# Scaling the weights in place for units 0 to 39 of a graph attention, and reordering a hand-written step table around it

## The chip, the cores and the metric

The kernel runs on one core of a Trainium2 chip. The metric is the device time in microseconds (us) of one execution, as the median of several runs. Five engines work side by side: TensorE (PE, with PEld for its weight loads), VectorE (DVE), ScalarE (ACT), GpSimd (POOL) and SyncE (SP), which only issues transfers here. They meet at semaphores.

## The reference

A decoder layer of three parts, each followed by a residual and a layer norm. In short:

```python
x = layernorm(x + attention(x, Wq, Wk, Wv, Wo))          # 4 batches of 256 rows, 32 heads of 8, causal
# graph attention: two layers per batch on ctx (256 nodes), 8 heads
def gat_layer(x, adj, W, a_self, a_neigh, b):
    feat = einsum('nf,hfo->hno', x, W)
    e = leaky_relu(attn_self[:, :, None] + attn_neigh[:, None, :], 0.2) + MASK_VAL * (1.0 - adj)
    alpha = softmax(e, axis=-1)                            # 8 heads x 256 x 256
    return elu(einsum('hnm,hmo->hno', alpha, feat) + b)
x = layernorm(x + gat(gat(ctx)))                           # adj is the x of the part before
x = layernorm(x + moe_ffn(x))                              # top 2 of 8 experts, 256 -> 1024 -> 256
```

## The kernel before

The program has three stretches. First (to about 110 us of the span) come projections, rotary tables and batch 0's attention. Then comes a stretch of 73 "steps" in which the graph attention of all batches runs, with the attention of batches 1 to 3 woven in. Last comes the expert stage, which the change does not touch.

**Units.** A graph layer is 8 units. A unit is two heads by 128 query rows, so its weights are a tile `es` of 128 x 2 x 256. There are 8 layers (`LAYERS`) and 64 units; layer L begins at step 8L. A unit n passes through the engines in this manner:

- PE `spread_n(j)` (L1490) broadcasts the neighbour term for two units into PSUM; ACT `fifth(j)` (L761) copies a fifth of it.
- DVE `mask_max(n)` (L1063, L1070) at step n makes the masked scores in `es` and their extreme. It waits for `fifth`.
- ACT `gexp(n)` (L767) at step n+1 takes the exponential in place and sums it.
- POOL `scale_p(n)` inverts the two sums (L635, a power) and multiplies the 128 x 128 identity by them (L638), which gives two diagonal matrices. They lie in `x2e` for n < `LATE` = 40, in `KS` from then on.
- PE `turn_p(n)` (L1500) at step n+3 multiplies `es` by the diagonal: this transposes and scales at once. ACT `pt_copy(n)` (L776) takes it out of PSUM. PE `agg` (L1511) sums the features.

**The attention woven in.** `S_STEP` places the scores (PE) with their maxima (`maxima`, DVE L976), which hand PSUM banks back to PE. `T_STEP` places the transposed scores with the exponentials (`exps`, ACT L751) and `values` (PE L1426). `NORM_STEP` places `normalise` (DVE L990, L991), two halves a batch. Behind a batch's second half PE runs the output projection `attn_proj` (L1444). At `OUT_STEP` DVE adds the residual and takes statistics (`attn_out`, L1014, L996, L1000); POOL takes the inverse root; DVE `attn_norm` (L1006, L1021) follows a step later, ahead of `mask_max`.

**The experts' first weights.** ACT `high_w1(e)` (L789) and DVE `low_w1(e)` (L959), two steps later, split each matrix. SP loads the next into the buffer that `low_w1` has freed (L483).

**Order.** Each engine has its own list of steps, written out in code: within a step an engine does its work strictly in the listed order, and a wait holds all that is behind it. The step tables say in which step a piece stands.

## Time and profile before

| | us |
|---|---|
| median of 3 runs | 598.52 (597.04 to 598.79) |
| the profiled execution | 597.33 |
| its span | 595.3 |
| PE busy | 460.8 |
| DVE busy | 395.1 |
| ACT busy | 321.7 |
| POOL busy | 227.6 |

The span is what the profiler covers; the profiled execution's own time is 2.0 us longer. Busy times overlap, so their shares say which engine has slack, not which one sets the end.

### The profile page before, as it was taken

How to read it: one execution, taken by the hardware profiler on the slowest of the kernel's cores; microseconds unless marked ns; L12 is line 12 of the kernel's file. 1: busy time of each engine (PE TensorE's matmuls, PEld its weight loads, DVE VectorE, ACT ScalarE, POOL GpSimd, SP SyncE). 2: the span in 40 equal slices, each digit the busy share in tenths (PEclk: the TensorE clock that was granted, in tenths of full speed). 3: DMA queues.
4: the chain of work that ended last, by engine and by line, in shares of the span. 5: the costliest groups of instructions: out<-in, count | busy, mean ns of one | idle time of the engine just before them, and what ended most of it. 6: DMA issues, size and time to landing. Idle time of an engine off the chain costs nothing.

```text
span 595.3 us, 13050 instructions
## 1 busy us (share of the span) xinstructions
PE 460.8 (77%) x4291; PEld 319.7 (54%) x4292; DVE 395.1 (66%) x1068; ACT 321.7 (54%) x800; POOL 227.6 (38%) x326
## 2 busy tenths in 40 slices
PE   8786877599667998778997768764159999999930
PEld 4432344246545555555656657543157878878820
DVE  4979546635689667897548888783836655655525
ACT  1311431277256997356874876873327566566524
POOL 7000000125256555254445859896501212212214
PEclk9958899599788999875998785798559999999985
DMA  8431200072002995900002900001656656656424
GB/s 240 112 89 50 51 3 1 20 189 69 24 19 50 261 297 156 303 5 3 2 2 74 347 5 21 16 2 43 219 175 240 255 212 240 249 210 246 169 82 156
DMA packets 42874, 73.00 MB, mean 123 GB/s; under 512 B 4788, under 2 KB 35332, under 8 KB 39492
## 3 DMA queue, kind: packets, MB, share of 16 engines
q1 hardware_dynamic: 40152, 66.68, 35.7%
q0 software_dynamic: 1872, 5.13, 2.4%
q10 hardware_dynamic: 804, 0.60, 0.3%
q8 instruction: 26, 0.43, 0.3%
q14 instruction: 20, 0.16, 0.1%
HBM read 30.49 MB, written 17.65 MB: 81 GB/s over the span
## 4 chain that ended last, share of the span: by engine, by line
PE 44%; DVE 21%; ACT 13%; POOL 8%; issue 6%; DMA 6%; SPq 1%; ACTq 1%; POOLq 0%; DVEq 0%
PE ps L1651 9%; DVE w L976 6%; PE ps L1500 6%; PE ps L1426 5%; PE ps L1664 5%; POOL KS L638 3%; ACT w L751 3%; PE ps L1666 2%; ACT work L767 2%; PE ps L1444 2%; DVE work L1063 2%; POOL grv L635 2%; PE ps L1511 2%; PE ps L1368 1%; PE ps L1357 1%
## 5 line engine op out<-in xcount | busy, mean ns | idle before, releaser
L635 POOL TENSOR_TENSOR grv<-psums,mone 128x2 f32<-128x2 f32 x64 | 58.6, 916 | 99.9 <-ACT work L767 99.8
L976 DVE TENSOR_REDUCE w<-ps 128x2 f32<-128x512 f32 (+1 forms) x96 | 63.5, 687 | 41.4 <-PE ps L1360 35.9
L883 ACT ACTIVATE work<-ps,b1T 128x128 f32<-128x128 f32 x184 | 52.0, 365 | 44.0 <-PE ps L1651 44.0
L751 ACT ACTIVATE w<-ps 128x512 f32<-128x512 f32 x96 | 54.0, 601 | 39.0 <-PE ps L1399 27.4
L1063 DVE SCALAR_TENSOR_TENSOR work<-ps,sself,work 128x256 f32<-128x256 f32 x128 | 55.6, 475 | 27.3 <-ACT work L761 27.0
L767 ACT ACTIVATE work<-work,mx 128x256 f32<-128x256 f32 x128 | 63.8, 505 | 3.8 <-DVE mx L1070 3.7
L776 ACT ACTIVATE work<-ps 128x512 f32<-128x512 f32 x64 | 38.3, 598 | 50.4 <-PE ps L1500 50.2
L1664 PE MATMUL ps<-w,work 128*128 x184 | 61.0, 379 | 0.2 <-DVE work L1243 0.2
L1243 DVE TENSOR_TENSOR work<-work 128x512 f16<-128x512 f32 x46 | 31.7, 692 | 43.4 <-ACT work L888 43.4
L638 POOL TENSOR_SCALAR x2e<-ident,grv 128x128 f32<-128x128 f32 x80 | 57.2, 726 | 3.9
L1500 PE MATMUL ps<-x2e,work 128*128 128x128 f32 x320 | 51.5, 312 | 2.5 <-POOL x2e L638 1.0
L1070 DVE CUSTOM_DVE_ANT_0 work<-work 128x256 f32<-128x256 f32 x128 | 49.9, 427 | 2.2
L1500 PEld LDWEIGHTS ps<-x2e,work 128*128 128x128 f32 x320 | 47.0, 222 | 6.8 <-issue 4.2
L1666 PE MATMUL ps<-w,work 128*128 x184 | 50.2, 273 | 0.0
L1426 PE MATMUL ps<-w 128*32 128x128 f32 (+1 forms) x1024 | 48.1, 331 | 1.4 <-DVE w L991 1.4
L1500 PE MATMUL ps<-KS,work 128*128 128x128 f32 x192 | 34.3, 338 | 15.2 <-POOL KS L638 14.1
L604 POOL TENSOR_SCALAR vare<-mv 128x2 f32<-128x2 f32 x12 | 2.8, 233 | 110.7 <-DVE mv L1000 110.7
L673 POOL CAST work<-selc 16x128 f16 x23 | 6.4, 280 | 98.9 <-DVE dest L1238 90.7
L1426 PEld LDWEIGHTS ps<-w 128*32 128x32 f32 x1024 | 29.5, 110 | 22.2 <-issue 6.9
L1500 PEld LDWEIGHTS ps<-KS,work 128*128 128x128 f32 x192 | 30.8, 244 | 18.4 <-POOL KS L638 16.7
L638 POOL TENSOR_SCALAR KS<-ident,grv 128x128 f32<-128x128 f32 x48 | 37.2, 786 | 2.4
L1651 PE MATMUL ps<-work,KS 128*128 128x128 f16 x576 | 36.1, 225 | 0.7 <-DMA KS<-w 0.7
(198 smaller groups left out, 983.6 us busy)
## 6 DMA issues: line engine op xcount, KB each, us to landing
w<-in_w SPq DMA_DIRECT2D x14, 1024.0 KB, 8.8
KS<-w SPq DMA_DIRECT2D x12, 1024.0 KB
work<-w SPq DMA_DIRECT2D x11, 1024.0 KB, 4.6
x_rows<-zero SPq DMA_DIRECT2D x8, 1161.0 KB, 11.6
work<-x_rows SPq DMA_DIRECT2D x23, 129.0 KB, 2.1
work<-in_w SPq DMA_DIRECT2D x2, 1024.0 KB, 5.5
w<-y_rows SPq DMA_DIRECT2D x8, 256.0 KB, 4.4
q_parts<-w SPq DMA_DIRECT2D x8, 192.0 KB, 2.8
```

The source lines that it names most:

```text
L635: nc.gpsimd.tensor_tensor(grv[:, n % 2, :], psums[:, n % RING, :], mone[:, :], ALU.pow).then_inc(recip_ready, 1)
L638: ins = nc.gpsimd.tensor_scalar(diag(n)[:, i, :], ident[:, :], grv[:, n % 2, i:i + 1], None, ALU.mult)
L751: nc.scalar.activation(PT[:, g % 2, u, :], ps[:, SB[k % 2], :], ACT.Exp, scale=SCALE).then_inc(t_free, 1)
L767: ins = nc.scalar.activation(es[:, n % RING, i, :], es[:, n % RING, i, :], ACT.Exp, scale=-1.0, bias=mx[:, n % RING, i:i + 1], accum_out=p ...
L883: ins = nc.scalar.activation(hid[:, P * f:P * f + P], ps[:, 2 + 2 * par + half, P * (f % 4):P * (f % 4) + P], ACT.Gelu_apprx_tanh, bias=b1 ...
L976: nc.vector.tensor_reduce(o, ps[:, s_bank(b, k), :].rearrange("p (h j) -> p h j", h=w), AX.X, ALU.max, negate=True).then_inc(s_free, 1)
L1063: ins = nc.vector.scalar_tensor_tensor(out=es[:, n % RING, i, :], in0=ps[:, EB[n // 2 % 2], S * i:S * i + S], scalar=sself[:, li % 2, it, ...
L1426: ins = nc.tensor.matmul(ps[32 * i:32 * i + 32, OB, S * part + P * kt:S * part + S], w, pt, start=(c == 0 and kt == 0 and part == 0), stop ...
L1500: ins = nc.tensor.matmul(ps[:, pb_bank("p", n), c0:c0 + 128], es[:, n % RING, i, 128 * jt:128 * jt + 128], diag(n)[:, i, :], start=True, s ...
L1651: ins = nc.tensor.matmul(ps[:, 2 + 2 * par + half, P * f:P * f + P], w[:, k, ws, c0:c0 + P], xp[:, par, k, xs, :], start=(k == 0 and xs == ...
L1664: nc.tensor.matmul(ps[:, 6 + par, :], gp[:, par, 0, k, :], w[:, at:at + 2 * D], start=(k == 0), stop=(k == 7), skip_group_check=True)
L1666: nc.tensor.matmul(ps[:, 6 + par, 0:D], gp[:, par, 1, k, :], w[:, at:at + D], start=False, stop=False, skip_group_check=True)
```

## The change

It has five parts.

1. For units below 40, POOL multiplies `es` itself (128 x 256 for each head, in place) by the inverse sums, and PE transposes it as it stands, against the identity. The diagonal stays for units 40 to 63.
2. POOL's wait for PE's turn of unit n-4 stands behind the power, and only from unit 44 on.
3. At the last step of a layer, PE's first broadcast for the next layer stands right behind `turn_p`, ahead of the scores and the sum. ACT's `fifth` for it moves ahead likewise.
4. Batches 1 and 3 are normalised one step earlier (5 and 37); the projection stays in steps 6, 24 and 38. `attn_out` stands ahead of the maxima of its step.
5. `low_w1` of matrices 1, 5 and 7 moves from steps 15, 23 and 31 to steps 16, 24 and 32.

```diff
-NORM_STEP = {(1, 0): 3, (1, 1): 6, (2, 0): 20, (2, 1): 24, (3, 0): 35, (3, 1): 38}
+NORM_STEP = {(1, 0): 3, (1, 1): 5, (2, 0): 20, (2, 1): 24, (3, 0): 35, (3, 1): 37}
+WO_STEP = {1: 6, 2: 24, 3: 38}
+W1_LOW_STEP = {k + LOW_AFTER + (k % 8 == 5): e for k, e in W1_STEP.items()}
...
                 pool.wait_ge(p_ready, n + 1)
                 wait(pool, p_scaled, n - 1)
-                wait(pool, pt_full, n - 3)
                 if n == LATE:
                     pool.wait_ge(t_full, B * HKV * SLOTS)
                 nc.gpsimd.tensor_tensor(grv[:, n % 2, :], psums[:, n % RING, :], mone[:, :], ALU.pow).then_inc(recip_ready, 1)
                 pool.wait_ge(recip_ready, n + 1)
+                if n >= LATE + 4:
+                    pool.wait_ge(pt_full, n - 3)
                 for i in range(2):
-                    ins = nc.gpsimd.tensor_scalar(diag(n)[:, i, :], ident[:, :], grv[:, n % 2, i:i + 1], None, ALU.mult)
+                    if n < LATE:
+                        ins = nc.gpsimd.tensor_scalar(es[:, n % RING, i, :], es[:, n % RING, i, :], grv[:, n % 2, i:i + 1], None, ALU.mult)
+                    else:
+                        ins = nc.gpsimd.tensor_scalar(diag[:, n % 4, i, :], ident[:, :], grv[:, n % 2, i:i + 1], None, ALU.mult)
...
-                    if r in (1, 3, 5) and k + 1 < UNITS:
+                    if r in (1, 3, 5, 7) and k + 1 < UNITS:
                         fifth((k + 1) // 2)
...
-                    if r == 7 and li + 1 < len(LAYERS):
-                        fifth((k + 1) // 2)
...
+                    for b in at_step(OUT_STEP, k):
+                        attn_out(b)
                     for b, g, u in at_step(S_STEP, k):
                         maxima(b, g, [u])
...
-                    for b in at_step(OUT_STEP, k):
-                        attn_out(b)
...
+                        if n < LATE:
+                            ins = nc.tensor.transpose(dst, src, ident[:, :])
+                        else:
+                            ins = nc.tensor.matmul(dst, src, diag[:, n % 4, i, :], start=True, stop=True)
...
                         turn_p(k - 3)
+                    if r == 7 and nxt < len(LAYERS):
+                        spread_n(4 * nxt)
...
-                    if r == 7 and nxt < len(LAYERS):
-                        spread_n(4 * nxt)
-                    for b, half in at_step(NORM_STEP, k):
-                        if half == 1:
-                            attn_proj(b)
+                    for b in at_step(WO_STEP, k):
+                        attn_proj(b)
```

How the instructions stand, at the three places that matter below. Line numbers of the changed kernel are one to six lower than those of before for the same work. First PE in step 7, from `turn_p(4)` on, before: the turn, three scores with their masks, the sum (32x256) and then the broadcasts for units 8 and 10 (nT, delta).

```order
L1500 MATMUL ps<-x2e,work 128x128 [waits pt_copied,p_scaled]
L1500 MATMUL ps<-x2e,work 128x128 x3
L1357 MATMUL ps<-ident_b,maskS 128x512 [waits s_free]
L1360 MATMUL ps<-KS,w 128x128 x4
L1365 MATMUL ps<-ident_b,maskS 128x2x128 [waits s_free]
L1368 MATMUL ps<-KS,w 128x256 x2
L1365 MATMUL ps<-ident_b,maskS 128x2x128 [waits s_free]
L1368 MATMUL ps<-KS,w 128x256 x2
L1511 MATMUL ps<-work 32x256 [waits feat_in,pt_copied]
L1511 MATMUL ps<-work 32x256 x7
L1490 MATMUL ps<-nT,delta 128x256 [waits slope_done,nT_read]
L1490 MATMUL ps<-nT,delta 128x256
```

The same place in the changed kernel.

```order
L1499 MATMUL ps<-ident,work 128x128 [waits pt_copied,p_scaled]
L1499 MATMUL ps<-ident,work 128x128 x3
L1487 MATMUL ps<-nT,delta 128x256 [waits slope_done,nT_read]
L1487 MATMUL ps<-nT,delta 128x256
L1354 MATMUL ps<-ident_b,maskS 128x512 [waits s_free]
L1357 MATMUL ps<-KS,w 128x128 x4
L1362 MATMUL ps<-ident_b,maskS 128x2x128 [waits s_free]
L1365 MATMUL ps<-KS,w 128x256 x2
L1362 MATMUL ps<-ident_b,maskS 128x2x128 [waits s_free]
L1365 MATMUL ps<-KS,w 128x256 x2
L1511 MATMUL ps<-work 32x256 [waits feat_in,pt_copied]
L1511 MATMUL ps<-work 32x256 x7
```

The turn is now against `ident`, and the first broadcast, L1487 in the new numbers, stands behind it and ahead of the scores; only the second is still behind the sum.

Second, DVE from the copy of the turned neighbour terms (nT) in step 7 to the norm at the head of step 8, before: three maxima, the residual (128x512) and its statistics, the norm.

```order
L1055 COPY nT<-ps 24x256 [waits nT_full]
L976 TENSOR_REDUCE w<-ps 128x4 [waits s_full]
L976 TENSOR_REDUCE w<-ps 128x2 [waits s_full] x2
L1014 TENSOR_TENSOR x<-ps,w 128x512 [waits x_in1_1,wo_ready]
L996 BN_STATS stats<-x 128x6 [waits dve_step]
L996 BN_STATS stats<-x 128x6
L1000 BN_AGGR mv<-stats 128x2 [waits dve_step]
L1000 BN_AGGR mv<-stats 128x2
L1006 TENSOR_SCALAR x<-x,mv,rstd 128x256 [waits rstd_ready]
L1006 TENSOR_SCALAR x<-x,mv,rstd 128x256
L1021 TENSOR_SCALAR work<-x 128x512 [waits x1_ready]
```

The same place in the changed kernel.

```order
L1052 COPY nT<-ps 24x256 [waits nT_full]
L1011 TENSOR_TENSOR x<-ps,w 128x512 [waits x_in1_1,wo_ready]
L993 BN_STATS stats<-x 128x6 [waits dve_step]
L993 BN_STATS stats<-x 128x6
L997 BN_AGGR mv<-stats 128x2 [waits dve_step]
L997 BN_AGGR mv<-stats 128x2
L973 TENSOR_REDUCE w<-ps 128x4 [waits s_full]
L973 TENSOR_REDUCE w<-ps 128x2 [waits s_full] x2
L1003 TENSOR_SCALAR x<-x,mv,rstd 128x256 [waits rstd_ready]
L1003 TENSOR_SCALAR x<-x,mv,rstd 128x256
L1018 TENSOR_SCALAR work<-x 128x512 [waits x1_ready]
```

The residual and its statistics now stand ahead of the maxima, so the maxima lie between the statistics and the norm that waits for POOL.

Third, POOL at unit 4, before: the power, two diagonals, and the next power.

```order
L635 TENSOR_TENSOR grv<-psums,mone 128x2 [waits p_scaled,p_ready]
L638 TENSOR_SCALAR x2e<-ident,grv 128x128 [waits recip_ready]
L638 TENSOR_SCALAR x2e<-ident,grv 128x128
L635 TENSOR_TENSOR grv<-psums,mone 128x2 [waits pt_full,p_scaled,p_ready]
L638 TENSOR_SCALAR x2e<-ident,grv 128x128 [waits recip_ready]
L638 TENSOR_SCALAR x2e<-ident,grv 128x128
```

And in the changed kernel.

```order
L629 TENSOR_TENSOR grv<-psums,mone 128x2 [waits p_scaled,p_ready]
L635 TENSOR_SCALAR work<-work,grv 128x256 [waits recip_ready]
L635 TENSOR_SCALAR work<-work,grv 128x256
L629 TENSOR_TENSOR grv<-psums,mone 128x2 [waits p_scaled,p_ready]
L635 TENSOR_SCALAR work<-work,grv 128x256 [waits recip_ready]
L635 TENSOR_SCALAR work<-work,grv 128x256
```

The wait for PE (pt_full) is gone, and each multiplication runs over 256 columns of `es` in place of 128 of the identity.

## Rows read from the trace of the kernel before

**Rows 1.** The page, chain that ended last by engine.

```profile
PE 44%; DVE 21%; ACT 13%; POOL 8%; issue 6%; DMA 6%; SPq 1%; ACTq 1%; POOLq 0%; DVEq 0%
```

**Rows 2.** Busy time of each engine in six windows of the step stretch.

```profile
110.00:150.00 40.00, 33.41 (x377) 17.92 (x375) 20.99 (x64) 24.44 (x61) 15.52 (x27) 0.88 0.42 106
150.00:193.00 43.00, 29.51 (x201) 22.37 (x202) 35.23 (x95) 21.55 (x54) 20.19 (x30) 0.82 0.11 27
193.00:231.00 38.00, 34.86 (x405) 22.76 (x404) 25.61 (x63) 36.04 (x80) 21.36 (x24) 0.98 0.93 264
231.00:281.00 50.00, 39.02 (x271) 27.39 (x268) 42.96 (x100) 23.76 (x59) 21.78 (x35) 0.76 0.37 107
281.00:313.00 32.00, 30.39 (x395) 19.70 (x388) 16.35 (x54) 25.11 (x66) 14.18 (x20) 1.00 0.01 3
355.00:411.00 56.00, 39.36 (x269) 30.79 (x269) 41.62 (x138) 41.23 (x107) 50.39 (x58) 0.79 0.05 18
```

Columns: window, length, busy us (instructions) of PE, PEld, DVE, ACT and POOL, granted TensorE clock (1.00 is 2.4 GHz, 0.50 is 1.2 GHz), DMA share, GB/s.

**Rows 3.** The chain by line, in windows 110:150, 150:193, 231:281 and 281:313.

```profile
by line: PE ps L1426 28.2%; PE ps L1399 7.5%; PE ps L1500 7.2%; PE ps L1404 7.2%; PE ps L1397 6.7%; ACT w L751 6.1%; PE ps L1406 4.9%; DVE w L976 4.8%; DMA w<-w 4.7%; SPq L467 4.4%; DVE w L990 4.2%; issue 3.9%; PE ps L1444 3.2%; DVE work L1
...
by line: DVE w L976 16.5%; PE ps L1500 13.9%; DVE work L1063 10.0%; PE ps L1444 8.8%; DVE work L1070 7.4%; issue 7.4%; DVE w L959 5.1%; DVE w L990 3.9%; PE ps L1470 3.4%; PE ps L1511 2.3%; PE ps L1357 2.0%; PE ps L1360 1.9%; DVE stats L996 
...
by line: DVE w L976 20.2%; PE ps L1500 13.6%; DVE w L959 8.8%; DVE work L1063 8.3%; DVE work L1070 6.3%; issue 4.9%; PE ps L1444 4.0%; DVE w L990 3.3%; PE ps L1357 3.3%; PE ps L1368 3.1%; PE ps L1426 2.9%; PE ps L1360 2.6%; PE ps L1365 2.1%
...
by line: PE ps L1426 22.2%; PE ps L1500 11.2%; ACT w L751 7.9%; issue 7.0%; ACT work L767 6.4%; PE ps L1399 6.1%; PE ps L1511 4.5%; PE ps L1404 4.3%; PE ps L1397 3.7%; PE ps L1490 3.4%; PE ps L1406 3.4%; ACT work L761 3.0%; DVE work L1063 2
```

**Rows 4.** Timeline of PE: two diagonal turns and one plain transpose.

```profile
168.07 2.07 PE L1500 MATMUL ps<-x2e,work 128*128 128x128 f32 x8
...
325.28 0.60 PE L1435 MATMUL ps<-ident,x2e 128*128 128x128 f32 x4
...
326.80 1.06 PE L1500 MATMUL ps<-x2e,work 128*128 128x128 f32 x8
```

Columns: start, duration, engine, line, operation, tiles, shape, count, and in brackets the idle time ahead with what ended it.

**Rows 5.** Groups of POOL's instructions with forms kept apart.

```profile
L638 POOL TENSOR_SCALAR x2e<-ident,grv 128x128 f32<-128x128 f32 x80 | 57.2, 726 | 3.9
...
L708 POOL TENSOR_TENSOR x2e<-x2e,w 128x512 f32<-128x512 f32 x2 | 2.3, 1173 | 1.2 <-ACT w L901 1.2
```

**Rows 6.** Timeline of DVE, steps 6 to 8.

```profile
149.79 1.75 DVE L990 RECIPROCAL w<-ps 128x256 f32<-128x256 f32 x1
...
157.81 1.98 DVE L976 TENSOR_REDUCE w<-ps 128x4 f32<-128x512 f32 x3 [4.02 <-PE ps L1360]
...
162.61 0.73 DVE L1006 TENSOR_SCALAR x<-x,mv,rstd 128x256 f32<-128x256 f32 x2 [1.15 <-POOL rstd L607]
...
163.84 0.88 DVE L1063 SCALAR_TENSOR_TENSOR work<-ps,sself,work 128x256 f32<-128x256 f32 x2
```

**Rows 7.** Timeline of PE, steps 6 and 7.

```profile
152.05 3.78 PE L1444 MATMUL ps<-w 128*128 128x256 f32 x8 [2.69 <-DVE w L991]
...
159.99 0.61 PE L1490 MATMUL ps<-nT,delta 128*128 128x256 bf16 x4
```

**Rows 8.** Timelines of PE and DVE, steps 38 and 40.

```profile
316.26 2.70 PE L1444 MATMUL ps<-w 128*128 128x256 f32 x8 [2.76 <-DVE w L991]
...
321.91 0.73 DVE L1006 TENSOR_SCALAR x<-x,mv,rstd 128x256 f32<-128x256 f32 x2 [1.15 <-POOL rstd L607]
```

**Rows 9.** Timeline of DVE, steps 16, 25 and 32.

```profile
197.55 0.88 DVE L1063 SCALAR_TENSOR_TENSOR work<-ps,sself,work 128x256 f32<-128x256 f32 x2 [2.39 <-ACT work L761]
...
246.81 2.57 DVE L976 TENSOR_REDUCE w<-ps 128x2 f32<-128x512 f32 x4 [1.37 <-PE ps L1368]
...
282.28 0.88 DVE L1063 SCALAR_TENSOR_TENSOR work<-ps,sself,work 128x256 f32<-128x256 f32 x2 [3.68 <-ACT work L761]
```

**Rows 10.** What PE's turn L1500 waited for (us, times); POOL's diagonals of unit 39.

```profile
  POOL x2e L638: 2.2, 2
...
324.55 1.44 POOL L638 TENSOR_SCALAR x2e<-ident,grv 128x128 f32<-128x128 f32 x2
```

**Rows 11.** SP's weight loads to landing; ACT's split of matrix 3.

```profile
DMA to landing us min/median/max: 6.0/7.3/18.4
...
207.25 1.94 ACT L789 ACTIVATE w<-w 128x2048 f16<-128x2048 f32 x1
```

More of the change, by code:

```diff
@@ L239, in decoder_layer @@
         x2T = KS[:, 0, :, :, :].rearrange("p a g n -> p (a g n)").bitcast(F32)[:, 0:2 * S].rearrange("p (a n) -> p a n", a=2)
-        late_diag = KS[:, 1].rearrange("p a g n -> p (a g n)").bitcast(F32).rearrange("p (r i c) -> p r i c", r=4, i=2)
-        def diag(n):
-            if n < LATE:
-                return x2e[:, 4 + n % 4, 0:D].rearrange("p (i c) -> p i c", i=2)
-            return late_diag[:, n % 4]
+        diag = KS[:, 1].rearrange("p a g n -> p (a g n)").bitcast(F32).rearrange("p (r i c) -> p r i c", r=4, i=2)
         W1now = [KS[:, :, :, :, :].rearrange("p b a g n -> p (b a g n)").bitcast(F16), work[:, 6144:8192].bitcast(F16)]
@@ L1110, in steps @@
                         normalise(b, half)
-                    for b in at_step(OUT_STEP, k):
-                        attn_out(b)
                     if k == OUT_STEP[2] + 2:
                         attn_norm(2)
-                    if k - LOW_AFTER in W1_STEP:
-                        low_w1(W1_STEP[k - LOW_AFTER])
+                    if k in W1_LOW_STEP:
+                        low_w1(W1_LOW_STEP[k])
                     if k - LOW_AFTER in W2_STEP:
@@ L1499, in turn_p @@
                         c0 = 256 * i + 128 * jt
-                        ins = nc.tensor.matmul(ps[:, pb_bank("p", n), c0:c0 + 128], es[:, n % RING, i, 128 * jt:128 * jt + 128],
-                                               diag(n)[:, i, :], start=True, stop=True)
+                        dst, src = ps[:, pb_bank("p", n), c0:c0 + 128], es[:, n % RING, i, 128 * jt:128 * jt + 128]
+                        if n < LATE:
+                            ins = nc.tensor.transpose(dst, src, ident[:, :])
+                        else:
+                            ins = nc.tensor.matmul(dst, src, diag[:, n % 4, i, :], start=True, stop=True)
                 ins.then_inc(pt_full, 1)
```

## The prediction

> **What bounds the kernel now.** I read the page's chain first: PE holds 44% of it, DVE 21%, ACT 13%, POOL 8% [rows 1]. That is a mean over stages with different limits, so I then cut the step stretch into windows [rows 2]. The reader is to see four kinds. In 110:150 and 281:313, where the transposed scores and the values of batches 1 and 3 run, PE is busy 33.4 of 40 and 30.4 of 32 us. In 193:231, the same work of batch 2 with the weight splits, ACT is busy 36.0 of 38. In 150:193 and 231:281, where the maxima are taken, DVE is busy 35.2 of 43 and 43.0 of 50, and the rest of its time it waits for PE. In 355:411 POOL is busy 50.4 of 56. The chain by line within the windows [rows 3] says what PE's turn L1500 is worth in each. Last I read the timelines where DVE and PE stand still for each other [rows 6 to 9].
>
> **Part 1, scaling in place.** PE: a turn is now 8 passes, 1.06 us at full clock and 2.07 at half [rows 4]; four transposes of the same size take 0.60. Both figures hold one tail, so I count half of a turn as gone: about 0.46 us at full clock, 1.0 at half. Forty units would give 18 to 40 us of PE time, but only what lies on the chain counts. L1500 is 7.2% of 40 us, 13.9% of 43, 13.6% of 50 and 11.2% of 32 [rows 3]: 2.9 + 6.0 + 6.8 + 3.6 = 19.3 us. Half is 9.6, the upper bound. In 193:231 ACT is the limit and I count nothing. In the two DVE windows the gain can't pass DVE's idle time, 7.8 and 7.0 us, and part of that is counted below; where a link gets shorter the next one shows. I take two thirds, **6.4 us**.
>
> POOL: two multiplications of 128x256 replace two of 128x128, 0.73 us each on the mean [rows 5]. No row has the new form. From below, the fixed part dominates and the price stays 0.73; the 128x512 sum at 1.17 us speaks for a low value. From above it doubles, 1.45. I take 1.0 to 1.2, so a unit's POOL time rises by 0.6 to 0.9 us. What hides it is that PE comes for a unit two steps later: of all turns before unit 40, PE waited for the diagonal in two cases, 2.2 us together [rows 10]. The thin place is unit 39: its diagonals end at 326.0 and PE turns it at 326.8 [rows 4, 10]. I charge **0.4 us**. Without the cover the price would be 40 x 0.9 = 36 us at most.
>
> The GPSIMD Engine Reference of the Trainium skill, section "Elementwise — side-by-side cycle accounting", gives about 1.8 cycles per element at best, which for 256 elements would be an estimated 0.4 us plus dispatch. By this page the price would lie near the lower bound and the charge for unit 39 would be nil; no run here shows the form yet.
>
> **Part 2, the moved wait.** POOL's waits in this trace are for ACT, DVE and issue, none for PE. Nothing.
>
> **Part 4, steps 5 to 8.** Now DVE normalises at the end of step 6, from 149.79 on; PE stands 2.69 us and projects from 152.05 to 155.83, at half clock; then comes the turn, then the scores; DVE stands 4.02 us until 157.81, and 1.15 more for the inverse root [rows 6, 7]. `mask_max(8)` begins at 163.84. With the change DVE's work up to `mask_max(7)` is the same in sum, so that still begins near 151.9. But the projection needs only step 5's normalisation; the PE stands for DVE in the scores of step 6 instead and projects about 0.7 us earlier, 151.3 to 155.1 if the clock is still low. DVE turns to the residual at about 155.2 (1.7 us), then finds its maxima ready (2.0), and the inverse root has come meanwhile. So the norm starts near 159.0, not 162.6: **3.6 us**. If PE's clock is full there the projection takes half, and the gain is all 4.02 + 1.15 = 5.2 us; if the standing only moves, the 1.15 remains. At steps 37 to 40 likewise: PE stands 2.76 us for the normalisation and projects from 316.26 [rows 8]. Moved to step 37, it lies where DVE now waits for ACT. No maxima follow in step 39, so the 1.15 stays. I take **2.0 us** (0 to 2.8).
>
> **Parts 4 and 5 at step 25.** `low_w1(5)`, 2.2 us, stood ahead of `mask_max(24)` and so ahead of batch 2's normalisation; now it is behind it, beside PE's projection. `attn_out(2)` fills DVE's wait of 1.37 us at 246.81 [rows 9]: **1.4 us**.
>
> **Part 3, the broadcast.** DVE waits for `fifth` at a layer's start 2.39 us at 197.55 and 3.68 at 282.28 [rows 9]. The first is in ACT's stretch, where only the filling of ACT's own gap counts, **0.5 us**; the second in PE's, where order alone gives nothing. PE now holds its scores until DVE has copied the turned terms; in this trace that copy is ready before or within a microsecond of the turn. In the POOL stretch an earlier start of layers 6 and 7 gives **1.0 us** (0 to 2).
>
> **Part 5, the load.** `low_w1(1)` ended at 195.2 and SP's load took 6.0 to 18.4 us, 7.3 median [rows 11]; ACT used it at 207.25. Issued some 3 us later, it lands at 204 to 207. I charge **0.5 us**.
>
> **Sum.** 6.4 + 3.6 + 2.0 + 1.4 + 0.5 + 1.0 - 0.4 - 0.5 = 14.0 us. PE is less busy afterwards, and the granted clock of 150:193 and 231:281 is 0.82 and 0.76 already [rows 2]. If it falls there to 0.5, a turn takes as long as a full-clock turn now, and a third of the first term goes: I take 2 us off, 12 us. From the profiled execution's 597.3 that gives 585.3; its time is 1.2 us under the median of the runs, so I say **586 us**.
>
> **The rivals.**
> *The gain is taken back by the next engine.* DVE has 7.8 and 7.0 us idle in its windows and most of it may be hand-overs that shift. For it: DVE at 82% and 86%. Against: the two long waits of step 7 have one cause each. Only part 4 and crumbs would stay, 3 to 6 us: 593.
> *Slower: TensorE loses its clock.* Transposes replace matmuls, and PE stands more. The section "Part 4: PE-mode transpose" of the Trainium skill's page TensorE: Matmul & The Clock Gate says that the full clock doesn't engage for transposes, as they don't count as PE-busy work in the same way. In rows: 193:231 holds 34.9 x 0.98 = 34.2 us of full-clock work, less 9 turns x 0.46 = 30.0; 281:313 holds 30.4 - 8 x 0.46 = 26.7. At a clock of 0.70 these need 42.9 and 38.1 us, 4.9 and 6.1 more than now, against 7.6 us that the other terms give without the turns: 3.4 us slower, 602. It decides where (30.0 + 26.7) / clock - 70 reaches 7.6, at a mean clock of 0.73 in the two windows. Against: in these stretches the values and scores keep PE busy nine tenths of the time.
> *POOL becomes the limit.* Units 8 to 31 take (282.28 - 163.84) / 24 = 4.9 us each [rows 6, 9]. A unit costs POOL a power (0.8 us) and two multiplications, so each must pass 2.05 us. At 2.5 us each, 40 units lose 0.9 each: +36, less the gains, 625. Against: nearly three times the price of half the size.
> *It does nothing.* All is cover: 598.
>
> **How the numbers follow.** Forecast 0.60; taken back 0.18; nothing 0.08; clock 0.12; POOL 0.02. A difference of 0.3% (1.8 us) is what a measurement of this kernel can tell from none. Faster: 0.78. Same: 0.08. Slower: 0.14. All upper bounds at once give 9.6 + 5.2 + 2.8 + 1.4 + 1.0 + 2.0 = 22 us (577), which I don't expect together; a third of the first term, the 1.15 of step 8 and parts 4 and 5 at step 25 give about 6 (592). The likeliest case's own range is 579 to 591. With the rival of 593 and half of no change, the range is 578 to 597.
>
> **What would show it.** In the changed profile: L1500's successor with 4 passes in place of 8 and about 0.6 us; POOL's 128x256 rows at 1.0 to 1.2 us and few waits of PE for them; no wait of PE for DVE ahead of the projection of steps 6 and 38; DVE's idle time at step 7 under 2 us and none for the inverse root at step 8; clock in 193:231 and 281:313 of 0.95 or more; the expert stage as long as before. I am wrong if the clock falls in those two stretches, if PE waits for POOL below unit 40, or if DVE's idle time has only moved.

## The result, and the profile after

| | before | after |
|---|---|---|
| median, us | 597.95 (596.14 to 598.79, 6 runs) | 593.22 (590.26 to 595.66, 6 runs) |
| the profiled execution | 597.33 | 590.62 |
| its span | 595.3 | 588.6 |

The ratio is 0.9917, 95% interval 0.9892 to 0.9942: 5 us faster, where 12 were forecast. A second series of the same kernel, five rounds beside the kernel before, gave 591.55 us and 0.9897 (0.9865 to 0.9929). The profiled execution is the second fastest of its series, so the pair of profiles differs by 6.7 us, more than the medians.

The page of the kernel after: busy time by engine, then the chain that ended last, which answers to [rows 1].

```profile
PE 440.6 (75%) x4112; PEld 297.4 (51%) x4132; DVE 398.6 (68%) x1068; ACT 322.0 (55%) x800; POOL 248.0 (42%) x326
...
PE 36%; DVE 22%; issue 11%; POOL 10%; ACT 10%; DMA 7%; SPq 1%; another core or an unknown queue 1%; ACTq 1%; POOLq 0%; DVEq 0%
```

PE has lost 20.2 us of busy time and 8 points of its share of the chain; POOL has gained 20.4 us.

Windows of the kernel after, laid at the same stages as [rows 2]: window, length, busy us (instructions) of PE, PEld, DVE, ACT and POOL, granted clock, DMA share, GB/s.

```profile
110.00:150.00 40.00, 30.75 (x354) 15.92 (x357) 21.80 (x64) 24.45 (x61) 17.71 (x25) 0.88 0.42 105
150.00:187.00 37.00, 23.43 (x174) 15.64 (x175) 34.55 (x94) 21.41 (x54) 25.99 (x32) 0.88 0.13 39
187.00:223.00 36.00, 30.51 (x365) 18.30 (x369) 26.04 (x62) 35.63 (x80) 23.48 (x23) 0.98 0.95 267
223.00:271.00 48.00, 33.56 (x239) 20.80 (x237) 44.37 (x108) 24.99 (x62) 28.41 (x35) 0.79 0.40 115
271.00:303.00 32.00, 27.27 (x361) 16.28 (x358) 17.79 (x49) 24.47 (x64) 18.84 (x21) 0.97 0.01 2
```

The DVE windows are shorter and fuller (34.6 of 37 where it was 35.2 of 43), ACT's window is a little fuller (35.6 of 36 where it was 36.0 of 38), and the clock is 0.98 and 0.97 in the two stretches where it was 0.98 and 1.00.

Where did the time go? The table gives the lead over the kernel before: the start of unit n's first exponential (ACT `gexp`) in the profile of before, less its start in the other profile, in us. Unit 0's column is the lead with which the stretch begins; what a kernel gains counts from there. Differences in the text are taken before rounding. Before, the exponentials of units 0 and 8 start at 125.55 and 168.7, those of the kernel after at 125.97 and 163.7.

```
unit                       0     8    16    24    32    40    48    56    63
after                   -0.4   5.0   7.6  11.6  10.6  11.9   8.2   6.2   6.0
after, second series    -0.6   4.8   7.4  11.5  10.5  11.8   8.1   6.0   5.8
late broadcasts back     0.4   5.9   7.4  10.9   9.5  10.9  10.4  10.8  10.6
 the same, repeated     -0.5   4.9   7.5  11.6  10.6  12.0  10.5  10.0   9.6
all broadcasts back      0.3   5.8   8.0   9.5   9.2  10.6   9.9  10.3  10.2
PE ahead, ACT as before -0.2   5.2   7.7  11.8  10.9  12.1   8.4   6.3   6.1
ACT ahead, PE as before -1.6   3.4   5.2   8.7   7.3   8.7   7.5   7.4   7.6
scaling alone            0.0  -0.2   0.9   1.2   4.3   4.1   3.3   3.3   3.2
part 4 alone             0.6   4.1   4.8   4.7   7.4   6.8   5.4   4.8   4.4
matmul by the identity   1.3   4.7   6.3   9.6   8.7   8.0   6.3   5.7   5.4
batch 3 in step 38       1.1   6.7   7.3  11.4  10.0  10.7   9.4   8.9   9.0
W1 load as before       -0.1   5.3   7.1   6.8   8.4   9.8   7.9   7.3   6.2
POOL's work doubled     -0.1   0.3  -4.0  -8.2  -9.1 -14.1 -15.9 -16.4 -16.2
```

First row: the kernel after leads by 11.9 us at unit 40, 12.4 from its start. Then it gives 3.7 us back by unit 48 and 2.0 more by unit 56. Units 48 and 56 open the last two layers. So the question is what happens in steps 47 and 55. (Not all of the 3.7 us lies there: the lead is 12.7 us at unit 44 and 10.8 at unit 46, and it is the same in the repetition with the late broadcasts back. There it stays near 10.5 up to unit 48, here it falls to 8.2.)

Timelines of PE in step 47, from the turn of unit 44 on. The kernel before:

```profile
343.66 2.04 PE L1500 MATMUL ps<-KS,work 128*128 128x128 f32 x8 [1.03 <-ACT work L776]
345.63 1.94 PE L1511 MATMUL ps<-work 128*32 128x256 f32 x16
347.50 0.61 PE L1490 MATMUL ps<-nT,delta 128*128 128x256 bf16 x2
...
348.30 1.06 PE L1500 MATMUL ps<-KS,work 128*128 128x128 f32 x8
```

The kernel after:

```profile
332.84 2.05 PE L1501 MATMUL ps<-KS,work 128*128 128x128 f32 x8 [0.46 <-ACT work L775]
336.02 0.61 PE L1487 MATMUL ps<-nT,delta 128*128 128x256 bf16 x2 [1.13 <-DVE nT L1052]
336.56 1.94 PE L1511 MATMUL ps<-work 128*32 128x256 f32 x16
...
338.96 1.92 PE L1501 MATMUL ps<-KS,work 128*128 128x128 f32 x8
```

And DVE's copy of the turned terms there:

```profile
335.69 0.27 DVE L1052 COPY nT<-ps 24x256 bf16<-24x256 bf16 x1
```

Before, PE sums behind the turn, and the copy is done (346.97 + 0.27 = 347.24) when the broadcast starts at 347.50. After, it stands 1.13 us for the copy, with the sum and the turn of unit 45 behind it, and that turn runs at 1.92 us instead of 1.06. Step 55 shows the same: the list of waits of the kernel after (us in total, times, longest), window 323:400, has one line for both.

```profile
PE ps L1487 <- DVE nT L1052: 3.0, 2, 1.9
```

### The profile page after: what moved, and what is told of

Its sections match the earlier page's. It is cut to its first block, busy times and chain, and to the rows that moved or that the text cites. A ratio compares the mean times of both kernels' runs of the same rounds, so it can differ in the third digit from the quotient of the medians.

```text
span 588.6 us, 12731 instructions
## 1 busy us (share of the span) xinstructions
PE 440.6 (75%) x4112; PEld 297.4 (51%) x4132; DVE 398.6 (68%) x1068; ACT 322.0 (55%) x800; POOL 248.0 (42%) x326
## 4 chain that ended last, share of the span: by engine, by line
PE 36%; DVE 22%; issue 11%; POOL 10%; ACT 10%; DMA 7%; SPq 1%; another core or an unknown queue 1%; ACTq 1%; POOLq 0%; DVEq 0%
PE ps L1650 9%; DVE w L973 6%; PE ps L1423 6%; PE ps L1663 5%; POOL KS L637 4%; ACT w L750 4%; POOL grv L629 3%; DVE work L1060 3%; PE ps L1665 3%; DVE work L1067 2%; PE ps L1441 2%; POOL x_rows L619 2%; ACT work L766 1%; DVE w L987 1%; PE ps L1401 1%
## 5 line engine op out<-in xcount | busy, mean ns | idle before, releaser
L629 POOL TENSOR_TENSOR grv<-psums,mone 128x2 f32<-128x2 f32 x64 | 56.9, 889 | 83.3 <-ACT work L766 83.2
L635 POOL TENSOR_SCALAR work<-work,grv 128x256 f32<-128x256 f32 x80 | 78.9, 998 | 3.9
L1067 DVE CUSTOM_DVE_ANT_0 work<-work 128x256 f32<-128x256 f32 x128 | 51.4, 438 | 2.2
L1501 PE MATMUL ps<-KS,work 128*128 128x128 f32 x192 | 37.7, 362 | 12.3 <-POOL KS L637 11.8
L1501 PEld LDWEIGHTS ps<-KS,work 128*128 128x128 f32 x192 | 33.9, 265 | 15.8 <-POOL KS L637 14.8
L1650 PEld LDWEIGHTS ps<-work,KS 128*128 128x128 f16 x576 | 35.2, 101 | 1.3 <-issue 1.2
L1362 PE MATMUL ps<-ident_b,maskS 128*128 128x256 bf16 x64 | 19.6, 306 | 20.9 <-DVE w L973 20.3
## 6 DMA issues: line engine op xcount, KB each, us to landing
x_rows<-zero SPq DMA_DIRECT2D x8, 1161.0 KB, 12.1
```

The costliest lines, as they stand in the source:

```text
L629: nc.gpsimd.tensor_tensor(grv[:, n % 2, :], psums[:, n % RING, :], mone[:, :], ALU.pow).then_inc(recip_ready, 1)
L635: ins = nc.gpsimd.tensor_scalar(es[:, n % RING, i, :], es[:, n % RING, i, :], grv[:, n % 2, i:i + 1], None, ALU.mult)
L1067: ins = nc.vector.tensor_tensor_reduce(out=es[:, n % RING, i, :], in0=es[:, n % RING, i, :], in1=Mt[:, b % 2, it, :], scale=1.0, scalar=3. ...
L1501: ins = nc.tensor.matmul(dst, src, diag[:, n % 4, i, :], start=True, stop=True)
L1650: ins = nc.tensor.matmul(ps[:, 2 + 2 * par + half, P * f:P * f + P], w[:, k, ws, c0:c0 + P], xp[:, par, k, xs, :], start=(k == 0 and xs == ...
```

## The experiments

Line numbers shift by a few between the kernels. The names in brackets are those that the expectations use. Each was timed beside the kernel before, and the ratio is to it.

**1. Late broadcasts back.** (e1_late_back) The kernel after, with both orders of part 3 as before in steps 47 and 55.

```diff
-                    if r in (1, 3, 5, 7) and k + 1 < UNITS:
+                    if r in (1, 3, 5, 7) and k + 1 < UNITS and (r < 7 or k < 40):
...
+                    if r == 7 and li + 1 < len(LAYERS) and k >= 40:
+                        fifth((k + 1) // 2)
...
-                    if r == 7 and nxt < len(LAYERS):
+                    if r == 7 and nxt < len(LAYERS) and k < 40:
...
+                    if r == 7 and nxt < len(LAYERS) and k >= 40:
+                        spread_n(4 * nxt)
```

> The changed kernel, with the broadcast and its copy in steps 47 and 55 back at their old place behind the sum; steps 7, 15, 23, 31 and 39 keep the new place. Theory A (the moved broadcast makes TensorE stand for VectorE's copy of the turned terms in steps 47 and 55, and ScalarE behind it): unit 40 begins about 11 us earlier than before, as in the changed kernel, and the lead is kept to the end, 9 to 12 us under the kernel before, ratio 0.980 to 0.985. Theory B (the lead is lost to a lower TensorE clock or to GpSimd at the head of the late stretch, whatever the order): same as the changed kernel, 5 to 7 us under before, ratio 0.989 to 0.992.

587.75 us, ratio 0.9849 (0.9822 to 0.9876), the fastest. Lead 10.9 at unit 40 and 10.6 at unit 63. The loss is gone. Its repetition, on another occasion:

> The kernel of e1_late_back once more, as the one that the other two of this call are read against: 586 to 590 us, 8 to 10 us faster than the kernel before. If it came at 593 us, the late broadcasts' cost (theory A of that run) would rest on the spread between runs alone (rival).

589.26 us, 0.9881 (0.9857 to 0.9906). That ratio lies above the 0.980 to 0.985 expected of experiment 1. Its PE timeline in step 47:

```profile
332.83 2.05 PE L1503 MATMUL ps<-KS,work 128*128 128x128 f32 x8 [0.46 <-ACT work L775]
334.81 1.94 PE L1513 MATMUL ps<-work 128*32 128x256 f32 x16
336.67 0.61 PE L1489 MATMUL ps<-nT,delta 128*128 128x256 bf16 x2
...
337.63 1.39 PE L1503 MATMUL ps<-KS,work 128*128 128x128 f32 x8
```

The turn starts at the same time as in the kernel after (332.83 and 332.84), DVE's copy at 335.69 in both, and only the order behind it differs. The sum starts 1.75 us earlier and the next turn 1.33 us earlier. The rest of the loss goes with the clock. Windows 332:337 and 337:342, the kernel after and then this one:

```profile
332.00:337.00 5.00, 3.41 (x20) 2.23 (x23) 4.62 (x20) 1.91 (x6) 2.69 (x4) 0.50 0.01 3
337.00:342.00 5.00, 5.00 (x35) 3.69 (x28) 4.72 (x17) 2.78 (x9) 1.92 (x3) 0.53 0.00 0
```

```profile
332.00:337.00 5.00, 4.54 (x29) 2.74 (x29) 4.62 (x20) 2.17 (x6) 2.69 (x4) 0.50 0.01 3
337.00:342.00 5.00, 5.00 (x37) 4.51 (x35) 4.76 (x16) 4.45 (x11) 2.20 (x3) 0.87 0.00 0
```

Both run at half clock (1.2 GHz) until 337. With PE busy 4.54 of those 5 us the clock is back at 0.87 in the next five; with 3.41 it is still 0.53, although PE is busy throughout. ACT does 4.45 us of work in that window instead of 2.78. At the turn of unit 46, which starts at 342.9 and 340.6 us, the kernel after is 2.3 us behind, for a stand of 1.13. Up to unit 44 the two profiles lead by the same to within 0.05 us; at unit 48 they are 2.3 us apart, at unit 56 3.8.

**2. All broadcasts back** (e2_bcast_back): part 3 undone in every layer.

> The changed kernel with the moved broadcast undone in all seven layer boundaries. Theory A: the early boundaries gave at most 1 to 3 us and the late ones cost 4 to 5, so this is 2 to 4 us under the changed kernel: ratio to before 0.982 to 0.986. If the moved broadcast is a gain on the whole: ratio above 0.992.

589.85 us, 0.9891 (0.9867 to 0.9916). The ratio is above the 0.982 to 0.986 expected and below the 0.992 of the rival. Counted from the start, its lead at unit 63 is 9.8, that of experiment 1 10.2 and 10.1. Between units 16 and 24 it wins 1.4 us where experiment 1 wins 3.5 and 4.1, but at unit 32 only 0.2 to 2.2 us of that are left. At unit 63 the early broadcasts are worth 0.3 to 0.4 us; the times don't separate the two. Where their gain goes, PE's timeline of the kernel after shows in step 31, where it also stands for the copy (in step 15 it does so for 0.36 us):

```profile
266.84 0.61 PE L1487 MATMUL ps<-nT,delta 128*128 128x256 bf16 x2 [1.05 <-DVE nT L1052]
```

From unit 24 to 32 experiment 1 loses 1.4 and 1.0 us, this one 0.3.

**3. PE or ACT?** (e5_pe_ahead, e6_act_ahead) The order of steps 47 and 55 was changed for one engine at a time: first PE's broadcast ahead and ACT's `fifth` as before (the first two pieces of experiment 1's diff), then the reverse (the last two).

> The changed kernel; in steps 47 and 55 TensorE's broadcast stays ahead of the sum, ScalarE's copy of it goes back behind the turn's copy. If TensorE's order alone costs (it stands for the turned terms with the sum behind it, and at the lower clock afterwards): 590 to 593 us, ratio 0.988 to 0.992, as the changed kernel. If ScalarE's order is the cost: 587 to 588, ratio near 0.985, as e1_late_back.

> The changed kernel; in steps 47 and 55 TensorE's broadcast goes back behind the sum, ScalarE's copy of it stays ahead of the turn's copy. If TensorE's order alone costs: near e1_late_back, ratio 0.984 to 0.987. If ScalarE's order costs: it now waits for a still later broadcast with the copy of unit 44 behind it, and the sum needs units up to 43 only, so at least as slow as the changed kernel, ratio 0.990 to 0.994.

PE ahead alone: 591.79 us, 0.9908 (0.9876 to 0.9941); lead 12.1 at unit 40, 8.4 at 48, 6.1 at 63, the curve of the kernel after. ACT ahead alone: 589.59 us, 0.9856 (0.98 to 0.9912); 8.7 at 40 and 7.6 at 63, the table's loss of 1.1 lying within that of experiment 1 (0.3 and 2.3). The two intervals overlap, the two profiles do not look alike: PE's order alone brings the loss. ACT's copy out of unit 44's turn stands 2.2 us longer behind `fifth` in the kernel after, and that costs nothing.

**4. Scaling alone** (e3_scale_only): the kernel before with parts 1 and 2.

```diff
+                    if n < LATE:
+                        ins = nc.gpsimd.tensor_scalar(es[:, n % RING, i, :], es[:, n % RING, i, :], grv[:, n % 2, i:i + 1], None, ALU.mult)
+                    else:
...
+                        if n < LATE:
+                            ins = nc.tensor.transpose(dst, src, ident[:, :])
+                        else:
```

> The kernel before with part 1 and 2 alone (GpSimd scales in place, TensorE transposes, units 0 to 39). My term for it was 6.4 us less 0.4: ratio 0.988 to 0.992. If the shorter turns are taken back by VectorE and the clock: ratio 0.996 to 1.0. If GpSimd's longer multiplications cost: above 1.0.

594.89 us, 0.9958 (0.9937 to 0.9979). That is between the two ranges expected. Lead 4.3 at unit 32, 3.3 from unit 48 on: half of the forecast 6.4. Up to unit 8 it gains nothing, so the 7.2% that L1500 holds of the first window's chain [rows 3] bought nothing. The clock fell there. Window 125:169, the kernel before and then this one:

```profile
125.00:169.00 44.00, 34.95 (x358) 22.98 (x359) 28.42 (x79) 23.16 (x63) 18.48 (x30) 0.90 0.31 80
```

```profile
125.00:169.00 44.00, 33.45 (x332) 20.30 (x335) 29.32 (x79) 22.92 (x63) 23.04 (x30) 0.83 0.30 79
```

Over the whole span the granted clock is 0.837 to 0.848 in the twelve runs of this kernel and 0.853 to 0.867 in the 18 runs of the kernel before beside it: no overlap. The lower clock stands beside the smaller gain; how much of it the clock took, no run shows.

**5. Part 4 alone** (e4_norm_only): the kernel before with the moved normalisations and the residual ahead.

```diff
-NORM_STEP = {(1, 0): 3, (1, 1): 6, (2, 0): 20, (2, 1): 24, (3, 0): 35, (3, 1): 38}
+NORM_STEP = {(1, 0): 3, (1, 1): 5, (2, 0): 20, (2, 1): 24, (3, 0): 35, (3, 1): 37}
+WO_STEP = {1: 6, 2: 24, 3: 38}
...
+                    for b in at_step(OUT_STEP, k):
+                        attn_out(b)
                     for b, g, u in at_step(S_STEP, k):
```

> The kernel before with part 4 alone (normalisation a step earlier for batches 1 and 3, residual ahead of the maxima). My terms were 3.6 + 2.0 us, and part of 1.4: ratio 0.988 to 0.991. If TensorE's standing has only moved and the inverse root's wait alone is saved: 1 to 2 us, ratio 0.996 to 0.998.

593.91 us, 0.9951 (0.9932 to 0.9969). It wins 3.5 us up to unit 8 and 2.7 between units 24 and 32, and loses 2.0 between 32 and 48. The ratio lies between the two ranges expected here too. So steps 5 to 8 hold, and batch 3's move gains nothing. Of part 4 only the residual's place in step 25 lies between units 24 and 32, so the 2.7 goes to it. Before, DVE stood 1.37 us for PE's scores there, ahead of the maxima [rows 9]; now it turns to the residual after 0.15:

```profile
240.67 0.69 DVE L1015 TENSOR_TENSOR x<-ps,w 128x512 f32<-128x512 f32 x1 [0.15 <-PE ps L1445]
```

The next run asks for batch 3's move beside the rest of the change.

**6. Batch 3 normalised in step 38** (e7_norm3_old), on top of experiment 1.

```diff
-NORM_STEP = {(1, 0): 3, (1, 1): 5, (2, 0): 20, (2, 1): 24, (3, 0): 35, (3, 1): 37}
+NORM_STEP = {(1, 0): 3, (1, 1): 5, (2, 0): 20, (2, 1): 24, (3, 0): 35, (3, 1): 38}
```

> The kernel of e1_late_back with batch 3's normalisation back in step 38. Theory A (moving batch 3's normalisation to step 37 gains nothing, because in step 38 its wait only goes over to the residual's reduction and the turn behind it): within 1 us of e1_late_back run beside it, 587 to 589 us, and it may be faster by up to 1.4 us, the loss that the run with the normalisation alone showed between units 39 and 40. Rival (the forecast's term of 2 us is there, hidden in the comparison): about 2 us slower than e1_late_back, with the loss between the masks of units 39 and 41.

589.77 us, 0.9894 (0.9862 to 0.9926), not separable from the repetition beside it. PE of the kernel after, steps 37 and 38:

```profile
302.38 1.09 PE L1499 MATMUL ps<-ident,work 128*128 128x128 f32 x4 [2.79 <-DVE nrest L1041]
...
304.09 3.71 PE L1441 MATMUL ps<-w 128*128 128x256 f32 x8
```

And of this experiment:

```profile
301.20 0.63 PE L1501 MATMUL ps<-ident,work 128*128 128x128 f32 x4 [0.99 <-DVE nrest L1043]
...
305.52 3.55 PE L1443 MATMUL ps<-w 128*128 128x256 f32 x8 [2.71 <-DVE w L990]
```

The change takes away PE's wait of 2.71 for the normalisation and makes a wait of 0.99 for `nrest` into one of 2.79: the normalisation now stands ahead of the masked scores and of that small work. Net the projection ends 1.3 us earlier, of which 0.6 us are an earlier arrival (unit 36's exponential). So the move is worth 0.7 us.

**7. The load of W1 as before** (e12_w1_old): part 5 undone, on top of experiment 1.

```diff
-W1_LOW_STEP = {k + LOW_AFTER + (k % 8 == 5): e for k, e in W1_STEP.items()}
+W1_LOW_STEP = {k + LOW_AFTER + 0: e for k, e in W1_STEP.items()}
```

> The kernel of e1_late_back with the load of the low halves of W1 for the layer's second half back in its old step. Theory A (the load behind step 24's fill matters only where the transfers around units 24 and 25 are the last thing waited for; forecast 0.5 us against the change, 1.4 us for it together with the residual ahead of the maxima in step 25): within 1 us of e1_late_back. Rival (the load held up step 25's fill): 1 to 2 us slower, with the loss between the masks of units 24 and 27 and kept to the end.

590.23 us, 0.9889 (0.9862 to 0.9916), again not separable by time. The profile shows where it differs: between units 16 and 24 its lead falls by 0.3 us where experiment 1 gains 3.5 and, repeated, 4.1. DVE's timeline in step 23, here and then in the repetition:

```profile
226.25 1.29 DVE L975 TENSOR_REDUCE w<-ps 128x2 f32<-128x512 f32 x2 [0.91 <-PE ps L1367]
227.45 2.28 DVE L958 SCALAR_TENSOR_TENSOR w<-w 128x2048 f16<-128x2048 f32 x1
229.65 0.87 DVE L1062 SCALAR_TENSOR_TENSOR work<-ps,sself,work 128x256 f32<-128x256 f32 x2
```

```profile
225.28 1.29 DVE L975 TENSOR_REDUCE w<-ps 128x2 f32<-128x512 f32 x2 [0.91 <-PE ps L1367]
226.49 0.87 DVE L1062 SCALAR_TENSOR_TENSOR work<-ps,sself,work 128x256 f32<-128x256 f32 x2
```

`low_w1` (L958, 2.28 us) stands ahead of the masked scores of unit 24 here. Between units 16 and 32 it wins 1.3 us, experiment 1 2.1 and 3.1: the move is worth 0.8 to 1.8 us there. Counted from the starts, 0.6 to 2.6 us of lead are missing at unit 32 (8.5 against 9.1 and 11.1) and 3.8 at unit 63, where the medians are only 1 us apart. So the profile speaks for the rival of this run: the move gains, and more than the 0.5 us that a late transfer was charged at.

**8. Matmul by the identity** (e9_matmul_ident) in place of the transpose below unit 40, on top of experiment 1: POOL's work stays, PE's turn is 8 passes again.

```diff
-                            ins = nc.tensor.transpose(dst, src, ident[:, :])
+                            ins = nc.tensor.matmul(dst, src, ident[:, :], start=True, stop=True)
```

> e1_late_back with a plain matmul against the identity in place of the transpose, units 0 to 39: same operands, 8 passes for 4. Theory A (the halved turn is the gain, the clock no cost): the lead at unit 40 falls from about 10 us to 5 to 7, about as much as the scaling part gave alone (5.0 at unit 39): ratio 0.989 to 0.993. Theory B (transposes cost clock what they save in passes): equal to e1_late_back or faster, ratio 0.983 to 0.986, with a higher granted clock in 193 to 313.

593.77 us, 0.9947 (0.9923 to 0.9971). Counted from the start it leads by 6.7 at unit 40 and 4.1 at unit 63, experiment 1 by 10.5 and 12.4, then 10.2 and 10.1: beside the other parts the halved turn is worth 3.8 to 5.7 us at unit 40 and 6 at unit 63. The ratios say 4.9 (0.0082 x 597), more than was expected. The clock, windows 187:223 and 271:303, here and in experiment 1:

```profile
187.00:223.00 36.00, 33.11 (x387) 21.81 (x390) 26.27 (x65) 34.30 (x75) 23.09 (x23) 0.97 0.89 264
271.00:303.00 32.00, 30.34 (x394) 19.16 (x396) 16.46 (x42) 26.26 (x68) 16.22 (x18) 1.00 0.01 3
```

```profile
187.00:223.00 36.00, 31.92 (x358) 18.40 (x361) 26.04 (x62) 35.13 (x76) 23.04 (x23) 0.91 0.89 262
271.00:303.00 32.00, 27.79 (x366) 16.01 (x362) 17.16 (x45) 24.98 (x65) 17.54 (x20) 0.98 0.01 2
```

With matmuls 0.97 and 1.00; with transposes 0.91 and 0.98 here, 0.98 and 0.97 in the kernel after. In these two windows those with transposes differ as much between themselves as from the one without. Behind them it is not so. Window 303:345, here and then in the repetition of experiment 1:

```profile
303.00:345.00 42.00, 30.95 (x199) 24.57 (x200) 34.95 (x126) 26.62 (x70) 28.62 (x38) 0.80 0.47 151
```

```profile
303.00:345.00 42.00, 32.20 (x198) 24.20 (x196) 34.22 (x123) 30.89 (x78) 27.63 (x36) 0.74 0.47 151
```

Every other profile of a kernel with transposes lies between 0.63 and 0.74 in this window (but for experiment 9's, which is in an earlier stage by then), and part 4 alone, which has none, at 0.80. In 345:400 it is the other way round, 0.72 here and 0.78 there. Over the whole span the ten runs here were granted 0.853 to 0.869, the ten of experiment 1 0.848 to 0.856. So the clock is somewhat lower with transposes. Whether that is because they are transposes or because PE is busy for less time, no run separates.

**9. POOL's work doubled** (e11_pool_double): experiment 1 with two more multiplications of 128x256 for each unit below 40, whose result nobody reads.

```diff
+                if n < LATE:
+                    for i in range(2):
+                        nc.gpsimd.tensor_scalar(x2e[:, 4 + (2 * n + i) % 4, 0:D], es[:, n % RING, i, :], grv[:, n % 2, i:i + 1], None, ALU.mult).then_inc(pool_extra, 1)
+                    pool.wait_ge(pool_extra, 2 * n + 2)
```

> e1_late_back with two more GpSimd multiplications of 128x256 ahead of the two that count, in every unit below 40, 2.0 us more a unit; their results are not used. If the slack between scaling and turn (2 to 11 us in most units) covers them: ratio within 0.003 of e1_late_back, with a charge at units 12, 17 and 39 where the slack is 2 us or less, 1 to 3 us in all. If GpSimd is near the path: 5 us or more slower than e1_late_back.

616.42 us, 1.033 (1.0273 to 1.0388). I had expected 1 to 3 us and it cost 27 to 29. POOL's groups in this kernel with forms kept apart (busy us, mean ns, idle before):

```profile
L636 POOL TENSOR_SCALAR x2e<-work,grv 128x256 f32<-128x256 f32 x80 | 87.2, 1101 | 3.9
L640 POOL TENSOR_SCALAR work<-work,grv 128x256 f32<-128x256 f32 x80 | 80.0, 1011 | 3.7
```

Its window 187:223, columns as above, and then, over the whole span, the first line of its list of PE's waits (us in total, times, longest):

```profile
187.00:223.00 36.00, 23.10 (x210) 12.76 (x213) 20.38 (x53) 23.24 (x53) 34.85 (x31) 0.76 0.74 220
```

```profile
PE ps L1506 <- POOL work L640: 25.2, 14, 3.8
```

POOL is busy 34.9 of 36 us and PE waits for it. A unit costs it 0.86 + 2 x 1.10 + 2 x 1.01 = 5.1 us, and the kernel after gives each unit (277.5 - 163.7) / 24 = 4.7 us (the starts of the exponentials of units 8 and 32). The prediction's own rule, that the two products must stay within the unit's time, gives a loss at once; I had looked only at PE's rare waits. But it gives 40 x 0.34 = 14 us of the 27 to 29, and what makes up the other half is not shown.

**10. The kernel after once more.** (e14_after_again)

> The changed kernel itself once more, in five rounds beside the kernel before, so that the ratio of the two late-broadcast runs (0.9849 and 0.9881) stands against two of the changed kernel. Theory A (the broadcasts in steps 47 and 55 cost 3 to 4 us): a ratio of 0.990 to 0.993, and in the profile the lead over the kernel before falls by 2.5 to 4.5 us between the turn of unit 44 and the turn of unit 47. Rival (the difference is the spread between runs): a ratio of 0.985 to 0.988.

591.55 us, 0.9897. The lead at the turns of units 44 and 46 falls from 10.7 to 7.9, the loss in the same place and size. In the medians, the two ratios of this kernel have a mean of 0.9907, the two of experiment 1 one of 0.9865: 0.0042 x 597 = 2.5 us. The intervals of the first pair don't touch, those of the second overlap; the profiles separate both.

## Where the prediction failed, and where it was right

**The step that failed: part 3, the late broadcasts.** "In the POOL stretch an earlier start of layers 6 and 7 gives 1.0 us (0 to 2)." It cost 3.8 us: counted from their starts, the kernel after leads by 6.4 at unit 63 in both its profiles, experiment 1 by 10.2 and 10.1. The ratios of the two series of each say 2.5. Experiment 3 puts it on PE's order alone. The premise was the sentence that the copy of the turned terms "is ready before or within a microsecond of the turn". No row was given for it, and step 7 alone was drawn. In the timeline of before the copy ends ahead of the turn's end at five of the seven layers' ends, but 0.67 us behind it in step 55, and in step 47, where the sentence is wrong, 1.54: unit 44's turn ends at 345.70, and DVE's copy runs from 346.97 to 347.24.

```profile
346.97 0.27 DVE L1055 COPY nT<-ps 24x256 bf16<-24x256 bf16 x1
```

In steps 47 and 55 DVE does the experts' routing ahead of that copy, and the sum was what PE did meanwhile. The prediction gave the wait no price at all, and in step 55 it came to 1.88 us although the sentence holds there. This term is wrong in sign: 1.0 and 3.8 make 4.8 us, where the pair of profiles misses 12 - 6.7 = 5.3, and the medians miss 7.

**Part 1** was forecast at 6.4. The row behind it is there: four transposes of 0.60 us for eight passes of 1.06 [rows 4]. Alone it gives 4.0 up to unit 40 and 3.2 at the end (2.5 by the ratio), beside the other parts 3.8 to 6.0, by experiment 8: so the term was too large, alone by half. Why it gives less alone is not shown; the clock of 0.83 where it was 0.90 (experiment 4) and DVE's stands that the other parts take away are two candidates. The price of POOL's new form was taken as 1.0 to 1.2 us, and the page of the kernel after has

```profile
L635 POOL TENSOR_SCALAR work<-work,grv 128x256 f32<-128x256 f32 x80 | 78.9, 998 | 3.9
```

998 ns: right, at the low end. The estimate of 0.4 us plus dispatch from the Trainium skill's GPSIMD Engine Reference, section "Elementwise — side-by-side cycle accounting", lies below it; 128 more columns than [rows 5] cost 0.27 us, or 0.37 by the form of experiment 9 that writes another tile as [rows 5] does (1101 against 726 ns). By these an estimated third to half of the price does not grow with the columns. That the cover holds was right (PE's turns below unit 40 wait for POOL once, 0.5 us), and the charge of 0.4 at unit 39 is not seen: the lead grows there. But the cover was thinner than the text made it sound (experiment 9).

**Part 4, steps 5 to 8**, was forecast at 3.6 us; alone it gives 3.5 at unit 8. DVE of the kernel after in step 7:

```profile
154.28 0.69 DVE L1011 TENSOR_TENSOR x<-ps,w 128x512 f32<-128x512 f32 x1 [1.33 <-PE ps L1441]
...
155.95 1.95 DVE L973 TENSOR_REDUCE w<-ps 128x4 f32<-128x512 f32 x3
157.82 0.82 DVE L1003 TENSOR_SCALAR x<-x,mv,rstd 128x256 f32<-128x256 f32 x2
```

Its waits of 4.02 and 1.15 us [rows 6] are now one of 1.33, and the norm starts at 157.82 (forecast 159.0). The projection (150.56, forecast 151.3) still runs at half clock, 3.67 us.

**Part 4, steps 37 to 40**, was forecast at 2.0 and is worth 0.7 in company (experiment 6), nothing alone. "Moved to step 37, it lies where DVE now waits for ACT" was wrong: DVE's wait there (5.69 us, ended by ACT) comes ahead of the normalisation, which waits 0.72 more for PE's values at 298.05, and what follows then stands behind it. A wait ahead of a moved piece doesn't hide the piece.

**Step 25, parts 4 and 5**: forecast 1.4, with 0.5 charged for the load. The residual's place gives 2.7 us by itself (experiment 5), the move of `low_w1` 0.8 to 1.8 beside the other parts (experiment 7), so the term was too small and the charge is not seen. They do not add: from unit 16 to unit 32 part 1 alone wins 3.4 and part 4 alone 2.7, and the kernel after 3.1 in all. The early broadcasts' 0.5 is of the right size.

**The clock**: 2 us were taken off for a fall in 150:193 and 231:281. At the same stages 0.88 and 0.79 were granted, 0.82 and 0.76 before: no fall. In the two windows of the rival it is 0.98 and 0.97, so the fall to 0.70 that the rival needs is not there. It came later, in a stage that the prediction did not look at. The same stage before and after:

```profile
313.00:355.00 42.00, 32.59 (x214) 25.66 (x212) 35.38 (x123) 29.99 (x77) 26.43 (x37) 0.80 0.47 151
```

```profile
303.00:345.00 42.00, 32.70 (x195) 24.60 (x194) 33.91 (x122) 28.58 (x72) 26.67 (x35) 0.70 0.47 151
```

Over the whole span the six runs of the kernel after were granted 0.839 to 0.852; the 18 runs of the kernel before beside experiment 4 were granted 0.853 to 0.867. What that costs was not measured by itself, so whether 2 us is the right size stays open. The rule of the Trainium skill's page TensorE: Matmul & The Clock Gate, section "Part 4: PE-mode transpose", that the full clock doesn't engage for transposes, would have the windows of the rival at a lower clock; the trace does not agree for such a mix. It would also have 303:345 lower, where the trace has 0.74 with transposes and 0.80 without, but so might a TensorE that is busy for less time, and no run here has transposes alone.

**The sum.** Up to unit 40 the terms give 6.4 + 3.6 + 2.0 + 1.4 + 0.5 - 0.4 - 0.5 - 2 = 11.0, and the profile has 12.4: errors of both signs, which cancel, and that is luck. Behind it 1.0 was forecast and the kernel loses 6.0, 3.8 of them by the broadcasts. The other 2.2 are not settled: in the two profiles of experiment 1 the lead falls by 0.3 and by 2.3 from unit 40 on. Half of it, 1.1 us up to unit 46, falls ahead of the first moved broadcast, in the kernel after and in that repetition alike; the cause stays open. Part 2 was costed at nothing, and no run looks at it alone. The rival "taken back by the next engine" had the time, 593, but not the cause: DVE's windows did give the gain. The expert stage takes 189.0 us from unit 63's copy to the end, 188.5 before.

## What to carry to other kernels

Before an instruction that waits is put ahead of one that doesn't, read at each of its places, not at one, when its input comes; here PE stands for it at four of seven layers' ends (0.36, 1.05, 1.13 and 1.88 us, in steps 15, 31, 47 and 55) and not at step 7, the one that was drawn ahead of the prediction. A stand of TensorE ahead of a rise of its clock can cost more than itself: 2.3 us for 1.13 here. A clock is to be read over the whole span too: the two windows named beforehand hardly moved, and the kernel's mean fell all the same. An engine's cover is its busy time for one unit against the time of a unit; rare waits for it say that there is slack, not how much.

## What was unexpected of the hardware

GpSimd's multiplication by a scalar of each partition takes 726 ns for 128x128 on the mean and 998 ns for 128x256 in place; written to another tile the latter took 1101. Behind five microseconds at half clock, of which TensorE was busy 4.54, the granted clock went to 0.87; behind five of which it was busy 3.41, it stayed at 0.53 although TensorE never stood in the next five. Transposes in place of the fp32 matmuls of forty turns left the granted clock of the two busiest stretches as it was, to within what two runs differ, but took it from 0.80 to 0.72 and 0.74 in 303:345, and from 0.853 to 0.869 over the whole span to 0.848 to 0.856.
